# A two-layer graph network: SyncE fetches single rows for one tile in 128 instead of one in 64

**Trace summary.** One profiled execution on the slowest core, in us unless ns is written; L12 is line 12 of the kernel. 1 busy time (PEld: TensorE's weight loads), 2 busy tenths in 40 slices (PEclk: granted clock), 3 DMA queues, 4 the chain that ended last, 5 costly groups with the idle time before them and its releaser, 6 DMA issues.

```text
span 3745.7 us, 53780 instructions
## 1 busy us (share of the span) xinstructions
PE 2023.7 (54%) x11221; PEld 1581.1 (42%) x11222; DVE 1889.7 (50%) x4571; ACT 762.1 (20%) x1322; POOL 1711.0 (46%) x1796
## 2 busy tenths in 40 slices
PE   2455546454554444545545545554455457577787
PEld 1244434343443343434334434443344346355455
DVE  6565545454554454545545545454445468233333
ACT  3000001111121122222222223232333335000000
POOL 5355544544444444544544454445444520444442
PEclk7677667677766776777667767676777677788788
DMA  4122222222222222323323333233122222554553
GB/s 121 27 56 59 65 60 69 68 71 69 73 75 74 75 77 78 80 77 82 86 77 82 83 87 85 77 95 87 46 54 55 55 49 87 200 175 155 167 167 129
DMA packets 157600, 323.38 MB, mean 86 GB/s; under 512 B 71077, under 2 KB 111839, under 8 KB 143219
## 3 DMA queue, kind: packets, MB, share of 16 engines
q1 hardware_dynamic: 33482, 153.14, 13.6%
q0 software_dynamic: 60864, 99.55, 12.3%
q10 hardware_dynamic: 63014, 68.51, 5.3%
HBM read 247.65 MB, written 73.38 MB: 86 GB/s over the span
## 4 chain that ended last, share of the span: by engine, by line
SPq 44%; issue 34%; PE 13%; another core or an unknown queue 2%; DVE 2%; DMA 1%; ACT 1%; DVEq 0%; ACTq 0%
SPq L483 35%; PE ps L867 9%; SPq L382 5%; SPq L383 2%; SPq L440 1%; PE ps L877 1%; PE ps L797 1%; PE ps L681 1%; PE ps L702 1%; DVE zone L1395 0%; ACT ps L1012 0%; PE ps L668 0%; PE ps L890 0%; DMA zone<-edge_t 0%
## 5 line engine op out<-in xcount | busy, mean ns | idle before, releaser
L600 POOL DMA_INDIRECT rows_buf<-table,index x1539 | 1472.7, 957 | 1561.4 <-DVE ps L1358 566.8
L797 PE MATMUL ps<-zone,planes 128*128 128x400 f16 x2352 | 660.5, 398 | 1021.0 <-DVE zone L1395 453.9
L1009 ACT ACTIVATE features_buf<-ps 128x800 f16<-128x800 f32 x392 | 327.8, 836 | 2276.6 <-PE ps L797 1187.8
L681 PE MATMUL ps<-wet,zone 128*128 128x96 f32 x3136 | 596.4, 355 | 357.0 <-DMA zone<-edge_t 332.3
L681 PEld LDWEIGHTS ps<-wet,zone 128*128 128x128 f32 x3136 | 596.3, 272 | 430.0 <-issue 232.6
L797 PEld LDWEIGHTS ps<-zone,planes 128*128 128x128 f16 x2352 | 263.3, 112 | 1216.8 <-issue 1159.1
L1395 DVE TENSOR_SCALAR zone<-iota_c,planes 128x400 f16<-128x400 int16 x2352 | 649.3, 330 | 59.9 <-issue 48.8
L1358 DVE TENSOR_TENSOR ps<-ps,rows_buf 128x768 f32<-128x768 f32 x171 | 164.9, 965 | 698.7 <-PE ps L681 357.3
L668 PE MATMUL ps<-onehot,features_buf 128*96 128x128 f32 x3120 | 470.0, 297 | 69.0 <-issue 68.8
L1157 DVE TENSOR_TENSOR onehot<-ps,dstf 128x1024 f32<-128x1024 f32 x196 | 237.9, 1214 | 472.5 <-remote 436.2
L668 PEld LDWEIGHTS ps<-onehot,features_buf 128*96 128x96 f32 x3120 | 427.7, 185 | 91.9 <-issue 78.8
(11 more groups left out here) (187 smaller groups left out, 809.6 us busy)
## 6 DMA issues: line engine op xcount, KB each, us to landing
zone<-edge_t SPq DMA_DIRECT2D x98, 768.0 KB
counts<-features_buf ACTq DMA_DIRECT2D x288, 200.0 KB
single<-table SPq DMA_DIRECT2D x3072, 0.4 KB
rows_buf<-counts SPq DMA_DIRECT2D x24, 1600.0 KB
rows_buf<-table,index POOLq DMA_INDIRECT x1539
planes<-counts SPq DMA_DIRECT2D x12, 1600.0 KB
table<-planes SPq DMA_DIRECT2D x5, 840.0 KB
final<-residual ACTq DMA_DIRECT2D x48, 48.0 KB
```

What stands on the lines that cost most here:

```text
L600: nc.gpsimd.indirect_dma_start(out=into[:, t, :], out_offset=None, in_=table, in_offset=bass.IndirectOffsetOnAxis(ap=at[:, t:t + 1], axis= ...
L681: last = nc.tensor.matmul(ea_ps[:, half, (t % TH) * D:(t % TH + 1) * D], edges[:, u, t * P:(t + 1) * P], wet[:, :], start=True, stop=True)
L797: nc.tensor.matmul(count_ps[:, bass.ds(banks[k], WC)], row_hot[:, u % 2, g * GS + k, :], pair_hot[:, g * GS + k, :], start=False, stop=Fal ...
L1009: nc.scalar.activation(count_out[:, k], bank, ACT.Copy, accum_out=row_sum[:, bass.ds(p, 1)]).then_inc(moved, 1)
```

**Old kernel.**

- time, median of 3 (range): 3771.37 us (3757.58 to 3777.5)
- span of the profiled execution: 3745.7 us
- its own time: not recorded; its span is 25.7 us (0.7%) under the median
- TensorE busy (matmul): 2023.7 us, 54%
- VectorE busy: 1889.7 us, 50%
- ScalarE busy: 762.1 us, 20%
- GpSimd busy: 1711.0 us, 46% (1539 gathers of node rows, 957 ns each)
- single rows from SyncE: 3072 transfers of 0.4 KB
- mean DMA rate: 86 GB/s

**Reference program.**

```python
h = jnp.maximum(_layernorm(x, axis=-1), 0.0)
# layer 0
ea = edge_attr @ W_edge.T + b_edge
msg = jax.nn.relu(h[src] + ea)
aggr = jax.ops.segment_sum(msg, dst, num_segments=6250)
h = (1.0 + eps) * h + aggr
x = x + jax.nn.relu(h @ W1.T + b1) @ W2.T + b2
```

**Modification.** The single rows are kept for the last tile of chunk 4 in every round of 16, and no longer for that of chunk 12, which GpSimd now gathers. SyncE issues them in the second half of a round, 32 rows in each of its four steps; in the first half it issues none. There is one row buffer instead of two, and SyncE waits, before it overwrites it, for the add of chunk 4. VectorE's wait for `rows_in[4]` counts with the changed number of transfers. Apart from this, register values that enter a wait (`at_least_zero`) are raised to zero or more by a register instruction first: five per chunk on TensorE, one each on VectorE per chunk and on ScalarE per pair of count windows.

```diff
@@ -149,8 +149,8 @@
         dstf = sb("dstf", [P, NC * T])
         first_bc = sb("first_bc", [P, NC])
         rel_x = sb("rel_x", [P, T])
-        single = sb("single", [P, 2, D])
-        single_at = sb("single_at", [1, 2, P], I32)
+        single = sb("single", [P, D])
+        single_at = sb("single_at", [1, P], I32)
         win_step = sb("win_step", [P, MAXWIN])
         iota_w = sb("iota_w", [P, WIN])
         iota_c = sb("iota_c", [P, WC], I16)
@@ -317,8 +317,8 @@
         index_in = [sem(f"index_in{h}") for h in range(2)]
         edges_in = [sem(f"edges_in{h}") for h in range(2)]
         rows_in = [sem(f"rows_in{u}") for u in range(RS)]
-        single_at_in = [sem(f"single_at_in{k}") for k in range(2)]
-        single_in = [sem(f"single_in{k}") for k in range(2)]
+        single_at_in = sem("single_at_in")
+        single_in = sem("single_in")
         singles_begun = sem("singles_begun")
         x_index = [sem(f"x_index{h}") for h in range(2)]
         x_rows = [sem(f"x_rows{u}") for u in range(NS)]
@@ -385,6 +385,14 @@
                 engine.free_register(r)
             return values
 
+        def at_least_zero(engine, value, most):
+
+            reg = engine.alloc_register(engine_name(engine) + "_low")
+            engine.reg_alu(reg, value, 0, ALU.max)
+            bounded = engine.snap(reg, min_val=0, max_val=most)
+            engine.free_register(reg)
+            return bounded
+
         names = [0]
 
         def engine_name(engine):
@@ -470,36 +478,32 @@
                 sp.wait_ge(add_done, c + 2 * RS)
                 load_index(c + IS, half)
 
-            flat_at = single_at[:, :, :].rearrange("a k e -> a (k e)")
-
-            def load_single(k, at):
-
-                sp.dma_start(single_at[:, k, :], tile_src[(ST + SU * T + k * RS * T) % P:][0:1, bass.ds(at, P)]
-                             ).then_inc(single_at_in[k], 16)
-
-            def single_rows(k, lo):
+            def load_single(at):
+
+                sp.dma_start(single_at[:, :], tile_src[(ST + SU * T) % P:][0:1, bass.ds(at, P)]).then_inc(single_at_in, 16)
+
+            def single_rows(lo):
                 for r in range(lo, lo + SR, SL):
-                    for e, row in enumerate(load(sp, flat_at, k * P + r, SL, [N - 1] * SL)):
-                        sp.dma_start(single[r + e:r + e + 1, k, :], table0[bass.ds(row, 1), :]
-                                     ).then_inc(single_in[k], 16)
-
-            for k in range(2):
-                load_single(k, 0)
+                    for e, row in enumerate(load(sp, single_at, r, SL, [N - 1] * SL)):
+                        sp.dma_start(single[r + e:r + e + 1, :], table0[bass.ds(row, 1), :]).then_inc(single_in, 16)
+
+            load_single(0)
             sp.wait_ge(table_out, 2 * NU * 16)
-            sp.wait_ge(single_at_in[0], 16)
+            sp.wait_ge(single_at_in, 16)
             for lo in range(0, P, SR):
-                single_rows(0, lo)
-            load_single(0, P)
+                single_rows(lo)
+            load_single(P)
 
             def single_step(i, u):
 
-                k = 1 - u // RS
-                if u % RS == 0:
-                    sp.wait_ge(single_at_in[k], (i + (1 if k else 2)) * 16)
+                if u == RS:
+                    sp.wait_ge(add_done, i * IS + (SU + 1 + RS))
+                    sp.wait_ge(single_at_in, (i + 2) * 16)
                     sp.sem_inc(singles_begun, 1)
-                single_rows(k, u % RS // 2 * SR)
-                if u % RS == RS - 2:
-                    load_single(k, i * P + (P if k else 2 * P))
+                if u >= RS:
+                    single_rows((u - RS) // 2 * SR)
+                if u == IS - 2:
+                    load_single(i * P + 2 * P)
 
             with sp.Fori(0, NC // IS - 1) as i:
                 for u in range(0, IS, 2):
@@ -511,10 +515,7 @@
                 edges_after(c, c // 2 % 2)
                 if c == NC - NS - IS + RS - 2:
                     index_after(c + 2 - RS, 0)
-                if c < NC - IS - NS + RS:
-                    single_step(NC // IS - 1, c - (NC - IS - NS))
-            sp.wait_ge(single_at_in[0], (NC // IS + 1) * 16)
-            sp.wait_ge(single_at_in[1], (NC // IS + 1) * 16)
+            sp.wait_ge(single_at_in, (NC // IS + 1) * 16)
 
             with sp.If(fast_of(sp) > 0):
                 def block_load(b):
@@ -606,7 +607,7 @@
                 if u % RS == 0:
                     pool.wait_ge(index_in[u // RS], (i + 1) * 16)
                 pool.sem_inc(gathers_begun, 1)
-                gather(rows[:, u % RS], table0, index[:, u], rows_in[u % RS], ST if u % RS == SU else tiles)
+                gather(rows[:, u % RS], table0, index[:, u], rows_in[u % RS], ST if u == SU else tiles)
 
             pool.wait_ge(table_out, 2 * NU * 16)
             with pool.Fori(0, NC // IS) as i:
@@ -801,7 +802,10 @@
             def steps_of(c):
                 values = load(pe, flat_meta, c * MW, SC + GC + 2,
                               [(CB - 1) * 512] * SC + [NPAIR] * GC + [MAXWIN, NC * MAXWIN])
-                return [(values[g * GS:(g + 1) * GS], values[SC + g]) for g in range(GC)], values[SC + GC:]
+                free = [at_least_zero(pe, values[SC + g], NPAIR) for g in range(GC)]
+                more_of, before_of = values[SC + GC:]
+                return ([(values[g * GS:(g + 1) * GS], free[g]) for g in range(GC)],
+                        [more_of, at_least_zero(pe, before_of, NC * MAXWIN)])
 
             def chunk(i, u, ends=False):
                 c = i * NS + u
@@ -834,7 +838,8 @@
                     last = nc.tensor.matmul(sum_ps[u % 2][:, 0:WIN], msg[:, u % 2, t, :], onehot[:, u % 2, t, :],
                                             start=(t == 0), stop=(t == T_END - 1))
                 last.then_inc(sum_done, 1)
-                more_sums(0, u, *load(pe, flat_tail, (c + 1) * 3, 2, [MAXWIN, NC * MAXWIN]))
+                more_of, before_of = load(pe, flat_tail, (c + 1) * 3, 2, [MAXWIN, NC * MAXWIN])
+                more_sums(0, u, more_of, at_least_zero(pe, before_of, NC * MAXWIN))
 
             with pe.Fori(0, NC // NS - 1) as i:
                 for u in range(NS):
@@ -923,6 +928,7 @@
                     for u in range(NS):
                         c = i * NS + u
                         more_of, before_of = load(pe, flat_tail, c * 3 + 3, 2, [MAXWIN, NC * MAXWIN])
+                        before_of = at_least_zero(pe, before_of, NC * MAXWIN)
                         pe.wait_ge(x_rows[u], (i + 1) * (16 * T))
                         pe.wait_ge(onehot_done, c + (1 + NC))
                         pe.wait_ge(acc_done, c + (1 + NC))
@@ -1003,7 +1009,7 @@
             def close(p, k, needed, kept):
 
                 bank = count_ps.rearrange("p (b c) -> p b c", b=CB)[:, PW * (k % PB):PW * (k % PB + 1), 0:WC]
-                act.wait_ge(step_done, needed)
+                act.wait_ge(step_done, at_least_zero(act, needed, SC + NSTEP))
                 if kept:
                     act.wait_ge(stored[k], p * (16 // OB) + (16 - k * (16 // OB)))
                 nc.scalar.activation(count_out[:, k], bank, ACT.Copy,
@@ -1166,6 +1172,7 @@
             def take_sums(layer, u, c, values):
 
                 n, before, first = values
+                before = at_least_zero(dve, before, NC * MAXWIN)
                 dve.wait_ge(sum_done, c + (1 + NS + layer * NC))
                 dve.wait_ge(acc_done, c + (2 + layer * NC))
                 add_window(layer, sum_ps[u % 2], first).then_inc(acc_done, 1)
@@ -1353,17 +1360,17 @@
                 dve.wait_ge(ea_done, i * IS + (u + 1))
                 into = rows[:, u % RS].rearrange("p (a b) d -> p a b d", b=TH)
                 rounds = i * (IS // RS) + (1 + u // RS)
-                if u % RS != SU:
-                    dve.wait_ge(rows_in[u % RS], rounds * (16 * T))
+                short = i * (2 * 16 * T - 16) + ((1 + u // RS) * 16 * T - (u // IS + (u % IS >= SU)) * 16)
+                if u % IS != SU:
+                    dve.wait_ge(rows_in[u % RS], short if u % RS == SU else rounds * (16 * T))
                     nc.vector.tensor_tensor(by_bank, by_bank, into, ALU.add).then_inc(add_done, 1)
                 else:
-                    k = u // RS % 2
-                    dve.wait_ge(rows_in[SU], rounds * (16 * ST))
+                    dve.wait_ge(rows_in[SU], short)
                     nc.vector.tensor_tensor(by_bank[:, 0], by_bank[:, 0], into[:, 0], ALU.add)
                     nc.vector.tensor_tensor(by_bank[:, 1, 0:TH - 1], by_bank[:, 1, 0:TH - 1], into[:, 1, 0:TH - 1],
                                             ALU.add)
-                    dve.wait_ge(single_in[k], (i + (u // IS + 1)) * (16 * P))
-                    nc.vector.tensor_tensor(by_bank[:, 1, TH - 1], by_bank[:, 1, TH - 1], single[:, k, :], ALU.add
+                    dve.wait_ge(single_in, (i + (u // IS + 1)) * (16 * P))
```

(1 more changed line is left out.)

**Effect.** The edit saved 8.1% of the run time.

The changed kernel takes 3462.34 us against 3764.47 us, ratio 0.919 with a 95% interval of 0.916 to 0.922. Forecast were 3290 us, 3200 to 3420: the direction was right, the gain is 302 us instead of 475.

The account below looks back on a forecast made before the run. SyncE's single-row transfers were taken to bound the edge stage. Removing 12 of 24 sets saves 540 us, less 65 us for gathers, register work and slower remaining rows: 475 us, about 3295 us; predicted 3290 us, 3200 to 3420.

Parts of the forecast that it names:

- a half round without rows goes at 9.3 us a chunk: Edge stage, eight chunks without single rows: 9.3 us per chunk, 74 us per half, 45 us saved, times 12 is 540 us.
- the stretch behind the last set: End of the edge stage, after the last 128 single rows: two adds two chunks apart, 8.7 us a chunk.
- the half without rows: Eight chunks of a round in which SyncE issues no single rows: forecast at 74 us.
- the case that GpSimd's rate bounds the light halves: Halves without single rows: GpSimd's gathers, 10.0 us per chunk of eight, set the pace; 3360 us in all.
- the 23 counted: Edge stage before, 306.80 to 3053.62 us: 23 sets of 128 single rows in 2746.8 us, 119.4 us each.
- the halves that keep rows: Remaining sets of 128 rows, with GpSimd's stalls gone: may grow by 2 or 3 us, 30 us in all.
- The forecast way to end slower: Edge stage: unstalled gathers hold remaining rows at 1.23 us, a round 241 us against 239, about 3815 us; chance of slower 0.02.
- The register work: Register instructions on TensorE and VectorE in every chunk: some 20 us given back.

**Why the gain came, and why it was smaller than forecast.**

**The direction was right: SyncE's in-order program bound the kernel before.** It issued 32 single rows between two loads of edges, everywhere. A round of 16 chunks took 249.7 us, 15.6 us a chunk. With rows in four of eight steps the round measured took 223.6 us, 14.0 us a chunk, and the whole kernel 3462 us against 3764 us. The difference of the spans, 273 us, lies wholly in the edge stage (276 us). The single rows' share of the chain of waits fell from 35% to 9%, TensorE's waits for edges from 332 to 24 us, and GpSimd's waits for row numbers from 471 to 117 us.

**Main cause of the shortfall: there is a second limit of 13.3 us a chunk right behind SyncE.** The forecast was a gain of 475 us, 302 us were measured. The step of the prediction that failed is that a half round without rows goes at 9.3 us a chunk. That came from the stretch behind the last set, where chunks took 8.7 us, and there GpSimd had nothing left to gather: its last gather ended at 3061 us, the two adds used started at 3073 and 3090 us. While it gathers, a chunk's burst of eight gathers, issued 1.25 us apart, holds back TensorE's completion signals. A typical add in the middle of the run was ready 4.67 us before its signal arrived, and the signal came 1.7 us after the last gather's issue. As the add itself releases the next burst, the two take turns: about 1.8 us from the add's start to the first gather, 9.7 us of gathers, 1.7 us until the next add. So eight chunks take some 8 x 13.3 = 106 us, and 74 us were forecast for the half without rows. The whole round was forecast at 74 + 122 = 196 us (half without, half with rows); 16 chunks at 13.3 us make 213 us. By this estimate 17 of the 28 us missing in a round of 223.6 us are this limit, and 11 us are the uneven intervals below. Where GpSimd stood idle, the signal came 0.014 us after the work, in the median. Three runs show the limit:

- With all single rows left out the kernel still took 3431.7 us, 31 us less than the change.
- With six gathers instead of eight besides, it took 2809.3 us, 622 us less; the usual interval fell from 13.3 to between 10 and 11 us.
- With eight gathers, no single rows, and adds that neither wait for the gathered rows nor read them, it still took 0.897 of the kernel before, against 0.906 with rows used (3441.2 and 3431.7 us, on two chips). So VectorE waited for TensorE's signal, not for rows.

The kernel before had these lags as well (those over 2 us sum to 411 us, in the changed kernel to 736 us); how much of its 411 us lay in time that SyncE's lateness cost anyway wasn't measured.

**The forecast treated GpSimd as a limit of rate.** It weighed 10.0 us a chunk of gathers against other engines' pace and noted that GpSimd is up to eight chunks ahead. The lead was real and of no use: as it is full, each burst waits for an add. The 3360 us named for the case that GpSimd's rate bounds the light halves was still 102 us too low.

**Two terms were off besides.** The stretch from 306.80 to 3053.62 us holds 22 sets, not the 23 counted, so a set cost 124.9 us and not 119.4. By itself that would have raised the forecast gain by 65 us. It hid part of the larger error, which was luck. And the halves that keep rows were to grow by 2 or 3 us; in the round measured, SyncE spent 139.3 us in one, 14 us more than in a set before. Counted in adds, though, the chunks beside which most rows are issued took 104.9 us for eight, and the other eight of the round 117.5 us: with a buffer of edges and gathers ahead, the rows' cost shows only behind them. The forecast way to end slower, all remaining rows at 1.23 us each for a set of 157 us and 3815 us in all, didn't come: in that round 32 rows took 26 to 39 us.

**Placement cost more than number.** At the end of four full steps SyncE is late: in the round measured, edges and row numbers went out at 1499 us, GpSimd stood 13.6 us for the numbers, and intervals of 21.8 and 17.7 us in the mean of the rounds end at chunks 2 and 3. In the kernel before there were two such places a round, at chunks 3 and 11, with 32.2 and 31.2 us. With the same rows spread over six steps the kernel took 3370.2 us, 92 us less than the change, and GpSimd's waits for row numbers were down to 23 us. Lateness isn't all of it: with no single rows at all nothing is late, and the kernel still took 61 us more than with the rows spread, with 27 intervals over 20 us against four. There the bursts come in uneven pairs; why spread rows avoid that no run tells.

**The register work was sized well enough.** 20 us were forecast for it; alone in the kernel before it cost 15 us, ratio 1.0031 (1.0010 to 1.0052), with the single rows as they were. What it costs in the changed kernel wasn't measured.

**What stays open.** How the hold comes about. With gathers of 32 rows instead of 128 (both with no single rows and adds that don't use the rows), and 43 MB moved instead of 101, the kernel took 3452.2 us against 3441.2 us, so the bytes aren't the cause. Whether it is GpSimd's issuing or the gathers' completions, and whether TensorE's work itself stands still or only its signals, no run tells. That several signals arrived 0.03 us apart, less than one of those matmuls takes by its record (0.33 us), speaks for the signals; so do the eight matmuls of the message sums (L669), 1.04 us together by their records, which lie between two signals 0.09 us apart. That is an argument, not a test. Nor is it shown why six gathers gained 0.8 us a chunk more than their two issues: fewer uneven intervals and a higher granted clock (0.813 against 0.757) came with it. The Trainium skill, "SBUF — State Buffer", "SBUF: two separate sides", says that of the engines' SBUF ports only the pair shared by VectorE and GpSimd causes contention and that TensorE waits for no one there. By that rule the hold would have to lie outside the SBUF ports; no run here tested it.

**What to carry to other kernels.**

Before a queue's work is taken away, look at a stretch in the middle of the kernel, not at its end, for the pace that would be left: at the end other queues have already fallen silent, here 8.7 us a chunk against 13.3. Where an engine's wait always ends the same short time after another engine's burst, suspect a tie that isn't in the program, and shorten the burst to test it. In an in-order queue that also issues critical loads, spread side work thinly over all the steps that have room: here that was worth 92 us at the same number of rows.

**What was unexpected of the hardware.**

- While GpSimd issues a run of eight indirect gathers (0.95 us each, 0.30 us between), TensorE's semaphore signals arrive late, several of them in a heap 1.7 us after the last issue (4.67 us late in the chunk shown, 4.7 us in the median of the changed kernel). With GpSimd idle the lag is 0.014 us. Two bursts back to back made an interval of 22.4 us.
- A gather that moves 32 rows took 0.87 us to issue in the median instead of 0.95 us, and left the interval as it is.
- SyncE's single-row transfers took 0.47 us each (15.0 us for 32) with GpSimd standing and 1.2 us (39 us) while it gathered.
